# A recommender tower on one core: nine of the 26 embedding tables picked on TensorE, the ids compared as integers, three one-hot buffers and new orders

**Profiler page.** One profiled execution on the slowest core, in us unless ns is written; L12 is line 12 of the kernel. 1 busy time (PEld: TensorE's weight loads), 2 busy tenths in 40 slices (PEclk: granted clock), 3 DMA queues, 4 the chain that ended last, 5 costly groups with the idle time before them and its releaser, 6 DMA issues.

```text
span 406.6 us, 13907 instructions
## 1 busy us (share of the span) xinstructions
PE 335.0 (82%) x5924; PEld 297.2 (73%) x5924; DVE 159.2 (39%) x651; ACT 137.9 (34%) x257; POOL 286.0 (70%) x295
## 2 busy tenths in 40 slices
PE   0539766997699967999899998999799869997756
PEld 0538656996499855998689977987699749985646
DVE  4486153542164321643355334543264135511010
ACT  2454321440333403334323423442253343331402
POOL 5877777777777777776777777777777777777000
PEclk9968986999879979899999999999999998999988
DMA  7983265332423132231324123141314223222000
GB/s 211 229 200 106 66 171 145 75 93 55 118 53 119 51 89 87 55 115 52 105 52 117 52 65 105 52 117 52 118 52 114 55 62 107 53 65 56 14 3 0
DMA packets 19520, 35.63 MB, mean 88 GB/s; under 512 B 8789, under 2 KB 11357, under 8 KB 19492
## 3 DMA queue, kind: packets, MB, share of 16 engines
q0 software_dynamic: 9216, 18.89, 18.3%
q1 hardware_dynamic: 10276, 16.32, 14.0%
HBM read 35.18 MB, written 0.01 MB: 87 GB/s over the span
## 4 chain that ended last, share of the span: by engine, by line
PE 65%; issue 11%; POOL 10%; ACT 6%; DMA 5%; SPq 2%; DVE 1%; ACTq 0%; POOLq 0%; DVEq 0%
PE group_ps L357 28%; PE mlp_ps L404 13%; PE gram_ps L382 12%; POOL emb L328 10%; PE mlp_ps L413 6%; DMA w_sb<-tbl 4%; PE group_ps L368 4%; ACT embT L475 4%; PE mlp_ps L421 2%; SPq L266 1%; PE mlp_ps L392 1%; ACT zT L530 1%; DMA emb<-tbl,idx 1%; ACT zT L475 1%; DVE onehot L607 0%
## 5 line engine op out<-in xcount | busy, mean ns | idle before, releaser
L328 POOL DMA_INDIRECT emb<-tbl,idx x288 | 285.3, 991 | 90.4 <-issue 86.2
L607 DVE TENSOR_SCALAR onehot<-pids 125x256 fp32r<-125x256 f32 x512 | 118.0, 301 | 83.5 <-PE group_ps L357 56.9
L475 ACT ACTIVATE embT<-group_ps 128x256 f32<-128x256 f32 (+1 forms) x144 | 82.2, 587 | 158.4 <-PE group_ps L357 118.0
L357 PE MATMUL group_ps<-onehot,table_hi 125*128 125x256 f32 x512 | 83.2, 308 | 24.7 <-DVE table_lo L614 12.7
L357 PEld LDWEIGHTS group_ps<-onehot,table_hi 125*128 125x128 f32 x512 | 71.3, 203 | 30.2 <-issue 23.4
L382 PE MATMUL gram_ps<-embT 128*32 128x27 f32 x4096 | 57.0, 200 | 31.0 <-issue 18.1
L382 PEld LDWEIGHTS gram_ps<-embT 128*32 128x32 f32 x4096 | 48.1, 114 | 42.1 <-issue 31.2
L357 PE MATMUL group_ps<-onehot,table_lo 125*128 125x256 f32 x512 | 76.1, 294 | 0.0
L629 DVE STREAM_TRANSPOSE grams<-gram_ps 128x864 f32<-128x864 f32 x16 | 17.3, 1083 | 139.9 <-PE gram_ps L382 139.9
L357 PEld LDWEIGHTS group_ps<-onehot,table_lo 125*128 125x128 f32 x512 | 70.4, 203 | 0.0
L404 PE MATMUL mlp_ps<-zT,w_sb 128*128 128x256 f32 (+1 forms) x288 | 63.0, 367 | 1.4 <-ACT zT L475 1.4
(11 more groups left out here) (27 smaller groups left out, 47.6 us busy)
## 6 DMA issues: line engine op xcount, KB each, us to landing
pids<-picked_ids SPq DMA_DIRECT2D x16, 512.0 KB, 4.3
emb<-tbl,idx POOLq DMA_INDIRECT x288, 2.6
w_sb<-tbl SPq DMA_DIRECT2D x3, 448.0 KB
feat<-dense_x SPq DMA_DIRECT2D x8, 128.0 KB, 4.0
zT<-dense_x SPq DMA_DIRECT2D x8, 128.0 KB
stage<-tbl SPq DMA_DIRECT2D x2, 448.0 KB
w_sb<-w_pairs SPq DMA_DIRECT2D x1, 512.0 KB
w_sb<-w SPq DMA_DIRECT2D x1, 512.0 KB
```

The costliest lines, as they stand in the source:

```text
L328: nc.gpsimd.indirect_dma_start(out=emb[t][:, n, :], out_offset=None, in_=tables[f], in_offset=bass.IndirectOffsetOnAxis(ap=idx[t][:, f:f + ...
L357: mm = pe.matmul(group_ps[n % 2][:, 0:NB], part[0:ROWS, k, c, :], onehot[k % OH_BUFS][0:ROWS, c, :], start=(r == 0 and c == 0), stop=(r == ...
L475: return nc.scalar.activation(o, x, ACT.Copy)
L607: last = nc.vector.tensor_scalar(onehot[k % OH_BUFS][0:ROWS, c, :], pidf[0:ROWS, k, :], float(c), None, ALU.is_equal)
```

**Old kernel.**

| what | value |
|---|---|
| median of 3 runs | 410.53 us (405.76 to 410.99) |
| the profiled execution's own time | 408.88 us |
| span of the profiled execution | 406.6 us |
| TensorE (PE) busy | 335.0 us, 82% |
| GpSimd (POOL) busy | 286.0 us, 70% |
| VectorE (DVE) busy | 159.2 us, 39% |
| ScalarE (ACT) busy | 137.9 us, 34% |
| mean granted clock of TensorE | 0.941 of full speed |

**Reference program.**

```python
e = jnp.stack([tbl_0[ids[:, 0]], ..., tbl_25[ids[:, 25]]], axis=1)      # 2048 x 26 x 128
combined = jnp.concatenate([e, r_dense_x[:, None, :]], axis=1)           # 2048 x 27 x 128
interact = jnp.einsum('bfd,bgd->bfg', combined, combined)
z = interact[:, _TRIU_I, _TRIU_J]                                        # 351 pairs
h = jnp.concatenate([z, r_dense_x], axis=1)                              # 479
h = jnp.maximum(h @ W_top1 + b_top1, 0.0)                                # 512
h = jnp.maximum(h @ W_top2 + b_top2, 0.0)                                # 256
y = h @ W_top3                                                           # 1
```

**Patch.** Table 22 goes over from the gathered to the picked tables: nine are picked, 17 are gathered. A third one-hot buffer is added. VectorE compares the int32 ids directly with a per-partition column of row numbers (`table_row`, one column for each chunk); before, ScalarE converted the ids to floating point, less the first row of the partition, and VectorE compared the result with a constant. The groups in which gathered tables are turned are 4, 4, 4, 4, 1 for the first tile and 4, 4, 3, 3, 2, 1 for the second; before, each tile had 4, 4, 4, 4, 2. The staging area for the high and low parts has room for three tables. The three orders are new.

```diff
@@ -34,20 +35,25 @@
 GSN = TPI * STEPS
-PICKED = [1, 12, 13, 14, 16, 17, 18, 20]
+PICKED = [1, 12, 13, 14, 16, 17, 18, 20, 22]
 GATHERED = [f for f in range(SPARSE) if f not in PICKED]
 NP_, NGA = len(PICKED), len(GATHERED)
 SLOTS = GATHERED + [SPARSE] + PICKED
 ROWS, CHUNKS = 125, 8
-OH_BUFS = 2
-HALF = len(PICKED) // 2
-
-
-
-T_GROUPS = [range(g, min(g + 4, NGA)) for g in range(0, NGA, 4)]
-NT = len(T_GROUPS)
-NTURNS = TPI * NT
-NGROUPS = NP_ + NTURNS
+OH_BUFS = 3
+HALVES = (range(0, NP_ // 2), range(NP_ // 2, NP_))
+
+
+
+def slot_groups(sizes):
+
+    ends = list(accumulate(sizes))
+    assert ends[-1] == NGA and max(sizes) <= 4
+    return [range(end - size, end) for end, size in zip(ends, sizes)]
+
+
+T_GROUPS = [slot_groups((4, 4, 4, 4, 1)), slot_groups((4, 4, 3, 3, 2, 1))]
+NGROUPS = NP_ + sum(map(len, T_GROUPS))
...
@@ -59,29 +65,31 @@
 FIRST = [
-    ("split", 0), ("split", 1), ("split", 2), ("split", 3), ("onehot", 2), ("pick", 0), ("split", 4), ("split", 5),
-    ("onehot", 3), ("onehot", 4), ("split", 6), ("onehot", 5), ("ids", 1), ("pick", 1), ("pick", 2), ("pick", 3),
-    ("pick", 4), ("onehot", 6), ("turn", 0, 0), ("turn", 0, 1), ("split", 7), ("turn", 0, 2), ("pick", 5), ("ids", 0),
-    ("onehot", 7), ("pick", 6), ("dense", 0), ("turn", 0, 3), ("pick", 7), ("turn", 0, 4), ("gram", 0, 0),
-    ("gram", 0, 1), ("onehot", 0), ("square", 0), ("onehot", 1), ("turn", 1, 0), ("turn", 1, 1), ("turn", 1, 2),
-    ("pairs", 0), ("turn", 1, 3), ("turn", 1, 4), ("gram", 1, 0), ("gram", 1, 1),
+    ("split", 0), ("pick", 0), ("turn", 0, 0), ("split", 1), ("split", 2), ("onehot", 3), ("turn", 0, 1), ("pick", 1),
+    ("split", 3), ("pick", 2), ("split", 4), ("onehot", 4), ("pick", 3), ("split", 5), ("onehot", 5), ("pick", 4),
+    ("split", 6), ("split", 7), ("onehot", 6), ("pick", 5), ("onehot", 7), ("turn", 0, 2), ("turn", 0, 3),
+    ("dense", 0), ("onehot", 8), ("split", 8), ("pick", 6), ("onehot", 0), ("turn", 0, 4), ("turn", 1, 0),
+    ("pick", 7), ("onehot", 1), ("pick", 8), ("turn", 1, 1), ("turn", 1, 2), ("onehot", 2), ("turn", 1, 3),
+    ("gram", 0, 0), ("turn", 1, 4), ("gram", 0, 1), ("turn", 1, 5), ("square", 0), ("gram", 1, 0), ("gram", 1, 1),
+    ("pairs", 0),
 ]
 ORDER = [
-    ("square", 1), ("pick", 0), ("ids", 1), ("onehot", 2), ("pick", 1), ("pairs", 1), ("turn", 0, 0), ("onehot", 3),
-    ("pick", 2), ("layer", 0), ("dense", 0), ("turn", 0, 1), ("onehot", 4), ("pick", 3), ("layer", 1), ("onehot", 5),
-    ("pick", 4), ("layer", 2), ("turn", 0, 2), ("onehot", 6), ("pick", 5), ("layer", 3), ("onehot", 7), ("pick", 6),
-    ("ids", 0), ("turn", 0, 3), ("onehot", 0), ("pick", 7), ("layer", 4), ("turn", 0, 4), ("gram", 0, 0),
-    ("gram", 0, 1), ("layer", 5), ("square", 0), ("turn", 1, 0), ("turn", 1, 1), ("layer", 6), ("turn", 1, 2),
-    ("pairs", 0), ("onehot", 1), ("turn", 1, 3), ("turn", 1, 4), ("gram", 1, 0), ("gram", 1, 1),
+    ("square", 1), ("turn", 0, 0), ("onehot", 3), ("pick", 0), ("pairs", 1), ("pick", 1), ("layer", 0),
+    ("turn", 0, 1), ("onehot", 4), ("pick", 2), ("onehot", 5), ("layer", 1), ("turn", 0, 2), ("pick", 3), ("pick", 4),
+    ("onehot", 6), ("pick", 5), ("pick", 6), ("onehot", 7), ("pick", 7), ("layer", 2), ("layer", 3), ("onehot", 8),
+    ("turn", 0, 3), ("onehot", 0), ("dense", 0), ("pick", 8), ("turn", 0, 4), ("layer", 4), ("onehot", 1),
+    ("turn", 1, 0), ("turn", 1, 1), ("layer", 5), ("turn", 1, 2), ("turn", 1, 3), ("onehot", 2), ("gram", 0, 0),
+    ("gram", 0, 1), ("turn", 1, 4), ("turn", 1, 5), ("square", 0), ("layer", 6), ("gram", 1, 0), ("gram", 1, 1),
+    ("pairs", 0),
 ]
 LAST = [
-    ("square", 1), ("pick", 0), ("ids", 1), ("onehot", 2), ("pick", 1), ("pairs", 1), ("turn", 0, 0), ("onehot", 3),
-    ("pick", 2), ("layer", 0), ("dense", 0), ("turn", 0, 1), ("onehot", 4), ("pick", 3), ("layer", 1), ("onehot", 5),
-    ("pick", 4), ("layer", 2), ("turn", 0, 2), ("onehot", 6), ("pick", 5), ("layer", 3), ("onehot", 7), ("pick", 6),
-    ("turn", 0, 3), ("pick", 7), ("layer", 4), ("turn", 0, 4), ("gram", 0, 0),
-    ("gram", 0, 1), ("layer", 5), ("square", 0), ("layer", 6), ("turn", 1, 0), ("turn", 1, 1),
-    ("pairs", 0), ("early", 0), ("early", 1), ("turn", 1, 2), ("early", 2), ("early", 3), ("turn", 1, 3), ("early", 4),
-    ("early", 5), ("early", 6), ("turn", 1, 4), ("gram", 1, 0), ("gram", 1, 1),
+    ("turn", 0, 0), ("pick", 0), ("square", 1), ("pairs", 1), ("pick", 1), ("onehot", 3), ("turn", 0, 1),
+    ("onehot", 4), ("layer", 0), ("pick", 2), ("onehot", 5), ("pick", 3), ("pick", 4), ("layer", 1), ("onehot", 6),
+    ("turn", 0, 2), ("onehot", 7), ("layer", 2), ("turn", 0, 3), ("pick", 5), ("pick", 6), ("pick", 7),
+    ("turn", 0, 4), ("layer", 3), ("pick", 8), ("dense", 0), ("onehot", 8), ("turn", 1, 0), ("layer", 4),
+    ("gram", 0, 0), ("gram", 0, 1), ("square", 0), ("layer", 5), ("turn", 1, 1), ("layer", 6), ("pairs", 0),
+    ("turn", 1, 2), ("turn", 1, 3), ("early", 0), ("early", 1), ("turn", 1, 4), ("early", 2), ("turn", 1, 5),
+    ("early", 3), ("gram", 1, 0), ("gram", 1, 1), ("early", 4), ("early", 5), ("early", 6),
 ]
...
@@ -157,10 +165,9 @@
         table_hi = sb("table_hi", [P, NP_, CHUNKS, D], F32R)
         table_lo = sb("table_lo", [P, NP_, CHUNKS, D], F32R)
         pids = sb("pids", [P, NP_, NB], I32)
-        pidf = pids.bitcast(F32)
         onehot = [sb(f"onehot{k}", [P, CHUNKS, NB], F32R) for k in range(OH_BUFS)]
-        row_int = sb("row_int", [P, 1], I32)
-        row0 = sb("row0", [P, 1])
+        row_int = sb("row_int", [P, CHUNKS], I32)
+        table_row = sb("table_row", [P, CHUNKS])
         feat = sb("feat", [P, NB])
         grams = sb("grams", [P, TPI, FEATS, FPAD])
         z = sb("z", [P, ZPAD])
...
@@ -310,7 +316,7 @@
         @block.gpsimd
         def _(pool):
-            nc.gpsimd.iota(row_int[:], pattern=[[0, 1]], base=0, channel_multiplier=-CHUNKS).then_inc(s_rows, 1)
+            nc.gpsimd.iota(row_int[:], pattern=[[1, CHUNKS]], base=0, channel_multiplier=CHUNKS).then_inc(s_rows, 1)
             nc.gpsimd.memset(ident[:], 0.0).then_inc(s_ident0, 1)
             pool.wait_ge(s_ident0, 1)
             nc.gpsimd.affine_select(out=ident[:], in_=ident[:], compare_op=ALU.not_equal, fill=1.0, base=0,
...
@@ -324,11 +330,13 @@
                         pool.wait_ge(s_group, i * NGROUPS + (turned(prev, t) - NGROUPS))
                     pool.sem_inc(s_gathering, 1)
-                    for n, f in enumerate(GATHERED):
-                        nc.gpsimd.indirect_dma_start(
-                            out=emb[t][:, n, :], out_offset=None, in_=tables[f],
-                            in_offset=bass.IndirectOffsetOnAxis(ap=idx[t][:, f:f + 1], axis=0),
-                        ).then_inc(s_gathered[t][n // 4], 16)
+                    for g, slots in enumerate(T_GROUPS[t]):
+                        for n in slots:
+                            f = GATHERED[n]
+                            nc.gpsimd.indirect_dma_start(
+                                out=emb[t][:, n, :], out_offset=None, in_=tables[f],
+                                in_offset=bass.IndirectOffsetOnAxis(ap=idx[t][:, f:f + 1], axis=0),
+                            ).then_inc(s_gathered[t][g], 16)
             gathers(0, None)
             gathers(1, FIRST)
...
@@ -459,27 +467,20 @@
         def turned_slots(t, g):
-            slots = T_GROUPS[g]
+            slots = T_GROUPS[t][g]
             return embT[:, t, :, :, slots[0]:slots[-1] + 1].rearrange("d q s f -> d s q f")
         feat_slot = embT[:, :, :, :, NGA].rearrange("d t q s -> d t s q")
         feat_view = feat.rearrange("d (t s q) -> d t s q", t=TPI, s=4)
         def turned_group(order, t, g):
-            k = len(T_GROUPS[g])
+            k = len(T_GROUPS[t][g])
             return group_ps[group(order, "turn", t, g) % 2][:, 0:k * P].rearrange("d (f s q) -> d s q f", f=k, s=4)
         @block.scalar
         def _(act):
             def copy(o, x):
                 return nc.scalar.activation(o, x, ACT.Copy)
-
-            def convert_ids(i, h):
-
-                act.wait_ge(s_pids[h], i * 16 + 16)
-                part = slice(h * HALF, (h + 1) * HALF)
-                nc.scalar.activation(pidf[:, part, :], pids[:, part, :], ACT.Identity,
-                                     bias=row0[:, 0:1]).then_inc(s_pidf[h], 1)
             def split_table(k):
...
@@ -559,13 +560,9 @@
                         layer(i, *what, 0, TILE)
                     elif kind == "pairs":
                         pairs_out(i if what == [0] else before, *what)
-                    elif kind == "ids":
-                        convert_ids(i if what == [1] else i + 1, *what)
             act.wait_ge(s_rows, 1)
-            copy(row0[:], row_int[:]).then_inc(s_row0, 1)
-            act.wait_ge(s_row0, 1)
-            convert_ids(0, 0)
+            copy(table_row[:], row_int[:]).then_inc(s_table_row, 1)
             iteration(0, FIRST, None, None)
             act.wait_ge(s_weights, 16 * WEIGHT_LOADS)
```

(28 more changed lines are left out.)

**Predicted.** GpSimd's gathers and TensorE were taken as nearly level bounds, with TensorE the bound after the change: 352.4 us work plus 45.6 us idle is 398 us span, plus 2.3 us about 400 us; range 388 to 414.

**After the run.** The kernel now needs 4.4% less time.

The changed kernel takes 391.32 us (median; 389.36 to 392.8), the kernel before 409.66 us beside it. The ratio is 0.956, with a 95% interval of 0.948 to 0.965. Medians and ratios here are of the fast runs: a run over 1.5% above the fastest of its kernel ran in a slower state and is left out. The span fell from 406.6 to 387.2 us, and the mean granted clock of TensorE went from 0.941 to 0.964.

The account below looks back on a forecast made before the run.

Parts of the forecast that it names:

- GpSimd's bound: GpSimd's gather stream: 16 gathers fewer at 1.30 us each end it near 355.5 us; same tail, time not below 388 us.
- TensorE's work: "+17.4 us": TensorE's busy time: eight more picks add 19.9 us, sixteen fewer transposes take off 2.5 us, giving 352.4 us.
- Idle time: "26 us of 71.6 go": TensorE's idle time over the whole run: some 26 of 71.6 us were expected to go, leaving 45.6 us.
- 10 at the start, since gathered rows can be turned while tables load: First 40 us on TensorE: about 10 us less idle, turning gathered rows during the wait for a low table part.
- 8 over the batches between, through the third buffer and the dropped conversion: Batches between first and last: about 8 us less TensorE idle, through the third one-hot buffer and no id conversion.
- 8 in the last batch: Last batch on TensorE: about 8 us less idle time, since its gathers end earlier.
- The rival that the forecast named: TensorE idle that orders don't reach: only some 6 us goes, about 420 us; slower by over 2% had chance 0.15.
- An integer compare should cost near what the float one did.: VectorE's one-hot compare: the integer form was expected to cost about the same as the float form; VectorE had room.

**Why the prediction was right, and where its steps were not.**

The forecast was 400 us, with a range of 388 to 414; 391.3 us was measured. The direction held, and so did the reason given for it in general, that TensorE is the bound and its idle time decides: TensorE's share of the chain of work that ended last went from 65 to 84%. The terms of the sum missed, and that the time still came out within 9 us of the forecast is partly luck: TensorE's work was put 18.1 us too high and its idle time 7.3 us too low.

**The main cause** is the new orders, and in them above all where the grams stand. A gram needs ScalarE's copy of the last turned group. In the old orders it stood straight behind that turn, so TensorE stood still while ScalarE copied; in the new ones other TensorE work stands between. With all else of the change kept and the old orders put back, the kernel took 414.0 us. With only the grams put back behind their own turns in six of the eight batches (and with them a turn behind a layer), it took 410.9 us against 391.3, and TensorE's waits for ScalarE's copies, 2.8 us in the changed kernel, were over 14 us. Its steady batch took 43.75 us; in the changed kernel it was 40.9 us, at a full granted clock in both. The mean granted clock was 0.966 with the grams put back and 0.964 without, so a higher clock is not what the placement gives.

**GpSimd's bound: "the stream ends near 355.5 us, with 30.3 us behind it".** The number came out, the last gather went out at 357.1 us, 30.1 us before the end, but by luck. The forecast took 1.30 us for each gather and no more waiting. The gathers' own time fell from 991 to 955 ns on average, some 10 us over 272 of them, and GpSimd's waits for TensorE rose by nearly 12 us, from 2.2 to 13.8 us. So GpSimd was held up by TensorE, which itself waited only 0.9 us for gathered rows, and set no bound of its own. That it was nearly level with TensorE before held: with 14 gathers left out, the kernel before took 400.8 us, some 8 to 10 us less, not the 18 us that 14 gathers at 1.30 us make.

**TensorE's work: "+17.4 us".** Mis-sized by 18 us, and this is the step that put the forecast too high. TensorE was busy 334.3 us, 335.0 before. The price of a pick is some 8 us of the miss: with nine picked tables and the old orders TensorE was busy 344.1 us, 9.1 more than before. The 2.49 us for a pick came from the busy times of two groups of matmuls that overlap, in part at a lower clock. In the chain of work that ended last a pick of 16 matmuls takes 1.92 us at full clock, 120 ns each, while the page shows 288 ns for one. Eight picks are then 15.4 us. The Trainium skill, "TensorE: Matmul & The Clock Gate", section "Back-to-back issue gap", gives 262 cycles for an isolated warm matmul of 256 columns, by estimate 109 ns at 2.4 GHz, and says that in a stream in which weights are loaded too, both set the spacing. The trace here, with a weight load for each matmul, shows 120 ns, which is the number to use.

The new orders are the other 10 us of the miss: with nine tables TensorE was busy 344.1 us in the old orders and 334.3 us in the new, at a mean granted clock of 0.959 and 0.964, and a steady batch 41.4 and 40.3 us. That breaks in the overlap of matmuls are counted as busy would explain it; no run tested this. Against the kernel before, the clock has a part as well. In the six middle batches TensorE was busy 245.2 us before and 244.8 after, though a batch at full clock had grown from 39.55 to 40.26 us. What the six held beyond that fell from 7.9 to 3.2 us, an estimate of what the stretches at a lower clock (0.90 to 1.00 by batch before, 0.93 to 1.00 after) gave back. The last batch ran at 0.95 before and 1.00 after. Why the clock rose was not tested.

**Idle time: "26 us of 71.6 go".** 18.7 us went, to 52.9 us, and not where it was forecast.

- "10 at the start, since gathered rows can be turned while tables load": wrong. The first batch went from 65.5 to 68.7 us, and its idle time from 30.5 to 32.2 us. The new order still has a pick first, and that pick began at 15.2 us (12.7 before): the first table reached ScalarE only at 12.6 us (10.2 before), and VectorE's low part followed. Gathered rows were late too: the second turned group waited for its rows until 20.1 us. After that VectorE held TensorE up, which waited 5.3 us for one-hots (4.6 before); VectorE was busy 44.8 us in that batch, 30.9 before, with a table more and a slower compare.
- "8 over the batches between, through the third buffer and the dropped conversion": the place was right, the size and the reason were not. Idle time fell by 16 us there (27.6 to 11.6), and it was the grams' waits, not the one-hot buffer, that the forecast should have named. They stood in the waits of the kernel before: 9.6 us of grams waiting for ScalarE.
- "8 in the last batch": 4.5 us (13.5 to 9.1). The whole batch got 6.2 us shorter; which part of its order did that was not tried.

The rival that the forecast named, idle time that orders don't reach, was real in one part: 18.1 us before and 17.8 us after stand ahead of grams where TensorE waited for nothing that the profile shows.

**"An integer compare should cost near what the float one did."** Wrong, 383 ns against 301, and it gives time back elsewhere: with the compare alone changed, and ScalarE's conversion of the ids dropped with it, the kernel before took 405.7 us, 0.989 of its time, some 4 us less. How much of that is the compare's and how much the conversion's was not separated.

**The ninth table**, which the forecast counted as relief for GpSimd, did little. Alone in the kernel before it cost time (417.0 us, 1.0145 of before, some 6 to 8 us). The changed kernel with eight picked tables took 394.3 us, where TensorE waited 10.4 us for gathered rows; with nine it waited 0.9 us and did a pick more in each batch. The 3 us between 394.3 and 391.3 lie within the intervals of both. The third one-hot buffer was not tried alone. In the old orders nothing is seen of it: from 417.0 us with the ninth table to 414.0 us with the compare and the buffer besides are 3 us, and the compare alone gave some 4.

The theories that were set up after the result did not come out whole either. That neither the orders nor the ninth table would give anything without the other was refuted by the run with eight tables; that run also showed the gather stream to be no fixed 1.30 us a gather.

**What to carry to other kernels.**

Read the list of waits for short ones that come back every round: 16 waits of 0.6 us looked like little in the kernel before, yet moving the grams away from the copies that they need, with no work taken out, was worth about 2.7 us a batch of 44. Price an added matmul by the step between starts in the chain of work that ended last, not by its busy or mean time, where matmuls overlap. Before work is moved from one engine to another, try the order alone: the run that kept the eight tables, with the new orders, compare and buffer, had nearly the whole gain.

**What the hardware showed that had not been expected.**

A slower compare on VectorE made GpSimd's gathers faster. With float ids against a constant, a compare of 125x256 took 301 ns, and gathers took 0.94 to 1.06 us in a steady stretch, 991 ns on average. With int32 ids against a column it took 382 ns, and the gathers 0.94 us there, 964 ns on average over the run; ScalarE's conversion of the ids was dropped as well. Gathers that had the float compare beside them took 1022 ns (median), those beside the integer compare 944 ns, the same as gathers beside which VectorE did nothing. A gather's own cost thus hangs on what VectorE runs beside it.

The Trainium skill, "SBUF — State Buffer", section "Who interferes with whom", says that VectorE in a mode with two ports and GpSimd share a pair of ports, which one of them holds for a whole instruction. The shorter gathers beside the slower compare agree with that in direction. Which mode either compare ran in is not shown by any run here.

A wait on another engine's copy costs TensorE more than the idle time that the page lists for it: with the grams put back, the gram that stood behind one transpose had 0.96 us of idle time ahead of it, but started 1.24 us after that transpose did, where a transpose in a run takes 0.11 us of TensorE's time (eight in 0.87 us).
